# New engine orders, PSUM banks and drain engines, and fewer idle matmuls, in an 8-core audio tower kernel

### What does this kernel compute?

```python
def reference(x, ...):                      # x: (32, 250, 128)
    h = batch_norm(conv3(sign(x), sign(kernel)))        # (32, 248, 64)
    a = layernorm(h)
    a = layernorm(a) * g1 + b1                          # attention, inner norm
    q, k, v = split(a @ qkv_w + qkv_b)
    p = softmax(q @ k.T + rel_bias[n, m]) * scale       # 248 x 248 per row
    h = h + layernorm((p @ v) @ proj_w + proj_b) * g2 + b2
    f = layernorm(h)
    gates = softmax(top2(f @ Wg.T + bg))                # 8 experts, 2 chosen
    return h + sum(gate[e] * (relu(f @ W1[e].T + b1[e]) @ W2[e].T + b2[e]) for e in range(8))
```

### What was edited?

All the calls of each engine's list are put in a new order, and with them the bank of each product and the counts in `ORDER`. Before, 24 idle matmuls open the kernel and 24 stand between stages, 14 of them before the second row's `z_T` and ten after it. After, 20 open it and 15 stand between stages, all in front of or at the second row's `z_T`. In the TensorE list all of the first layer stands before the second, but for `w2(0)`. Some drains change engine: VectorE takes `z_T_out(1)`, `keys_out(0)`, `centre_ffn(2)` and `centre_ffn(3)`, GpSimd takes all the `residual`s and all the `add_last`, and part of `add_products` change places. Names that move are the same functions. The diff, with most of `BANKS` and `ORDER` left out:

```diff
--- before.py
+++ after.py
@@ -44,37 +44,37 @@
 
 
 BANKS = [
-    "rows conv3 v1_0 k3_1 s6 pT5 w1_1 gate0_1 xT2 gate2_0 w1_36 w1_27 w1_18 cT2 last0 w1_41 last3".split(),
...
+    "rows zT0 v1_0 k2_0 s4 pT5 v3_0 gate0_0 w1_5 w1_27 w1_31 w1_45 w1_23 w1_40 y6 out2".split(),
...
 ]
 
 
 ORDER = {
-    "normalise_in": "0 1 3 2",
-    "stats": "0.0 0.1 0.2 0.3 1.0 2.0 1.3 1.2 2.3 1.1 2.2 2.1",
...
-    "exps": "1 0 7 6 5 4 2 3",
...
+    "normalise_in": "0 1 2 3",
+    "stats": "0.0 0.1 0.2 0.3 1.0 2.0 1.1 1.2 2.1 2.2 1.3 2.3",
...
+    "exps": "1 0 3 2 5 4 6 7",
...
+    "combine": "0 1 2",
 }
 
 
@@ -329,7 +329,7 @@
                     dst = w1_sb[C * e2:C * e2 + C, :, :].rearrange("p (r k) n -> p r (k n)", k=2)[:, pairs, :]
                     sp.dma_start(dst, src).then_inc(s_w1[i], 16)
             sp.dma_start(w2_sb[:], w2T).then_inc(s_w2, 16)
-            combine_broadcast(0); combine_broadcast(1); combine_broadcast(2); store(0); store(2); store(1); store(3)
+            combine_broadcast(0); combine_broadcast(1); combine_broadcast(2); store(1); store(2); store(0); store(3)
             sp.wait_ge(s_out, 2 * 16 * NB)
 
 
@@ -555,19 +555,19 @@
                                             id_twice, start=False, stop=(j == NJ - 1))
                 fills(last, f"out{b}")
 
-            keep_busy(psum[USE["inv"][0]], 24)
+            keep_busy(psum[USE["inv"][0]], 20)
             pe.wait_ge(s_const, 1)
             pe.wait_ge(s_part, 16)
             pe.wait_ge(s_chan, 16)
-            row_spread(); conv(0); inv_rows(); shift(0); qkv_weights(warm=4); conv(1, warm=6); value_weights()
-            shift(1); conv(2); attn_weights(); conv(3); z_T(0); shift(2); shift(3); keys(0, warm=1); values(0)
-            scores(0, warm=3); z_T(1); values(1, warm=6); z_T(3); prob_T(1); z_T(2); prob_T(0); keys(1); keys(3)
-            keys(2); values(3); values(2); scores(3); scores(2); attend(0); prob_T(7); scores(1); prob_T(6); prob_T(5)
-            prob_T(4, warm=1); attend(3, warm=2); prob_T(2); prob_T(3, warm=1); attend(2); x_T(0); attend(1); w1(0)
-            w1(2); w1(6); gate(0); w2(0); w2(1); x_T(3); x_T(2); w1(4); w1(16); gate(2); x_T(1); comb_T(0); w1(18)
-            gate(1); w1(8); w1(13); w1(15); w1(10); w1(9); w1(12); w1(11); comb_T(1); comb_T(2); w2(4); w2(5); w2(2)
-            w2(6); w2_last(0); w2(9); w1(14); w1(20); w1(22); w2_last(2); w2(8); w2(10); w2_last(1); w2_last(3)
-            out_all(0); out_all(2); out_first(3); out_all(1); out_last(3)
+            row_spread(warm=1); conv(0, warm=1); inv_rows(warm=2); shift(0); conv(1, warm=1); conv(2, warm=2)
+            shift(1); shift(2); qkv_weights(warm=2); conv(3, warm=1); shift(3); attn_weights(warm=1); z_T(0, warm=2)
+            value_weights(); z_T(1, warm=2); keys(0); values(0); values(1); keys(1); scores(0); z_T(2); z_T(3)
+            scores(1); keys(2); keys(3); values(2); prob_T(1); prob_T(0); scores(2); prob_T(3); attend(0); prob_T(2)
+            scores(3); prob_T(5); prob_T(4); attend(1); attend(2); prob_T(7); prob_T(6); values(3); x_T(0); attend(3)
+            w1(0); gate(0); w1(4); w1(2); x_T(2); x_T(1); w2(0); w1(6); gate(1); w1(13); w1(14); comb_T(0); x_T(3)
+            w1(15); w1(16); w1(18); w1(22); comb_T(1); gate(2); w1(12); w1(11); w1(8); w1(10); w1(9); w1(20)
+            comb_T(2); w2(5); w2_last(1); w2(2); w2(1); w2(4); w2(6); w2(9); w2(8); w2(10); w2_last(2); w2_last(0)
+            w2_last(3); out_all(1); out_all(2); out_first(3); out_all(0); out_last(3)
 
 
         @block.scalar
@@ -663,15 +663,15 @@
                 act.dma_start(out_rows[b][HANKEL_ROWS:T], o_sb[b][HANKEL_ROWS:T]).then_inc(s_out, 16)
 
             act.wait_ge(s_part, 16)
-            row_spread_out(); inv_rows_out(); qkv_weights_out(); centre_in(0); attn_weights_out(); z_T_out(0)
-            centre_in(1); keys_out(0); values_out(0); centre_in(3); z_T_out(1); exps(1); exps(0); z_T_out(3)
-            z_T_out(2); prob_T_out(0); keys_out(1); values_out(3); values_out(2); exps(7); exps(6); exps(5); exps(4)
-            prob_T_out(7); prob_T_out(6); exps(2); prob_T_out(4); exps(3); prob_T_out(5); centre_ffn(0); prob_T_out(3)
-            prob_T_out(2); x_T_out(0); centre_ffn(3); relu(1); relu(5); relu(4); centre_ffn(2); relu(13); gate_exp(0)
-            centre_ffn(1); x_T_out(3); relu(12); relu(8); relu(33); relu(32); comb_T_out(0); gate_exp(2); relu(37)
-            relu(17); relu(27); gate_exp(1); relu(30); relu(31); relu(21); relu(19); relu(18); relu(25); comb_T_out(1)
-            comb_T_out(2); relu(29); relu(28); relu(40); relu(41); relu(45); relu(44)
-            store_last(0); store_last(2); store_last(1); store_last(3)
+            row_spread_out(); inv_rows_out(); centre_in(0); qkv_weights_out(); centre_in(1); centre_in(2); z_T_out(0)
+            attn_weights_out(); centre_in(3); values_out(0); keys_out(1); z_T_out(2); z_T_out(3); exps(1); exps(0)
+            keys_out(2); exps(3); prob_T_out(0); keys_out(3); exps(2); values_out(2); exps(5); exps(4); prob_T_out(2)
+            prob_T_out(5); prob_T_out(4); exps(6); exps(7); centre_ffn(0); prob_T_out(7); prob_T_out(6); values_out(3)
+            x_T_out(0); centre_ffn(1); relu(0); relu(1); gate_exp(0); relu(8); relu(4); x_T_out(1); relu(5); relu(13)
+            relu(12); relu(27); gate_exp(1); relu(28); comb_T_out(0); relu(26); relu(29); relu(30); relu(33); relu(37)
+            relu(45); comb_T_out(1); gate_exp(2); relu(22); relu(23); relu(17); relu(21); relu(20); comb_T_out(2)
+            relu(41)
+            store_last(1); store_last(2); store_last(0); store_last(3)
 
 
         @block.gpsimd
@@ -715,10 +715,10 @@
             nc.gpsimd.memset(ones[:], 1.0)
             nc.gpsimd.memset(half[:], -0.5).then_inc(s_const, 1)
             pool.wait_ge(s_const, 1)
-            bn_powers(); residual(0); power(LN_IN, 0); power(LN_IN, 1); power(LN_IN, 3); power(LN_IN, 2)
-            power(LN_ATTN, 0); power(LN_FFN, 0); power(LN_ATTN, 3); power(LN_ATTN, 2); power(LN_FFN, 3)
-            power(LN_ATTN, 1); power(LN_FFN, 2); power(LN_FFN, 1); add_products(1); add_products(2); add_last(2)
-            add_products(5)
+            bn_powers(); residual(0); power(LN_IN, 0); residual(2); power(LN_IN, 1); power(LN_IN, 2); residual(3)
+            power(LN_IN, 3); residual(1); power(LN_ATTN, 0); power(LN_FFN, 0); power(LN_ATTN, 1); power(LN_ATTN, 2)
+            power(LN_FFN, 2); power(LN_FFN, 1); power(LN_ATTN, 3); power(LN_FFN, 3); add_products(0); add_products(1)
+            add_last(1); add_products(4); add_last(2); add_last(0)
 
 
         @block.vector
@@ -787,6 +787,9 @@
                 wait_filled(dve, name)
                 drains(nc.vector.tensor_scalar(dst, src, sign, add, ALU.mult, ALU.add), name)
 
+            def z_T_out(b):
+                drain(f"zT{b}", zT[b][:], product(f"zT{b}")[:, 0:T], -1.0, 1.0)
+
             def keys_out(b):
                 for j in range(NJ):
                     drain(f"k{b}_{j}", kk[b][:, j * T:(j + 1) * T], product(f"k{b}_{j}")[:, 0:T])
@@ -802,12 +805,6 @@
 
             def x_T_out(b):
                 drain(f"xT{b}", xT[STEP_OF[b]][:, row_columns(b)], product(f"xT{b}")[:, 0:SEQ], -1.0)
-
-            def residual(b):
-
-                wait_drained(dve, f"conv{b}")
-                wait_drained(dve, "rows")
-                nc.vector.tensor_tensor(hb[b][:], h[b][:], by_row(ln2b, NJ), ALU.add).then_inc(s_hb, 1)
 
             def ln_source(i, b):
                 if i == LN_ATTN:
@@ -850,8 +847,8 @@
                 nc.vector.tensor_tensor(centred[i // 2][b][:], by_tile(mv[i][b][:, :, 0], C), src, ALU.subtract
                                         ).then_inc(s_ctr[i][b], 1)
 
-            def centre_in(b):
-                centre(LN_IN, b, h[b][:])
+            def centre_ffn(b):
+                centre(LN_FFN, b, h2[b])
 
             def normalise_in(b):
                 dve.wait_ge(s_ctr[LN_IN][b], 1)
@@ -1031,14 +1028,6 @@
                     one, other = acc[i - 1], prod[first + 2]
                 nc.vector.tensor_tensor(acc[i][:], one[:], other[:], ALU.add).then_inc(s_acc[i], 1)
 
-            def add_last(b):
-
-                s, cols = STEP_OF[b], row_columns(b)
-                dve.wait_ge(s_acc[2 * s + 1], 1)
-                wait_drained(dve, f"last{b}")
-                nc.vector.tensor_tensor(total[b][:], acc[2 * s + 1][:, cols], prod[PAIRS * s + PAIRS - 1][:, cols], ALU.add
-                                 ).then_inc(s_total[b], 1)
-
             def finish_half(b):
 
                 wait_filled(dve, f"out{b}")
@@ -1056,31 +1045,31 @@
                     dve.wait_ge(s_half[b], 1)
                     drains(nc.vector.tensor_tensor(o_sb[b][:], halves[:, :, 1, :], o_half[b][:], ALU.add), f"out{b}")
 
-            bn_variance(); projection_stats(); bn_offsets(); projection_moments(); ln_addend(); projection_centred()
-            kernel_signs(); sign(0); bn_shifted(); bn_gains(); bn_shifts(); bias_stats(); ln_matrix(); conv_out(0)
```

(57 more changed lines are left out.)

### What does the profiler show before the change?

How to read it: one execution, slowest core, us unless ns; L and a number is a source line. 1 busy time by engine, 2 the same in 40 slices (tenths; PEclk the granted TensorE clock), 3 DMA queues, 4 the chain that set the end, 5 groups by cost and what they waited for, 6 DMA issues and landing times.

```text
span 62.9 us, 1493 instructions; the slowest of 8 cores (60.1 to 62.9 us)
## 1 busy us (share of the span) xinstructions
PE 57.0 (91%) x435; PEld 38.4 (61%) x435; DVE 43.6 (69%) x229; ACT 33.0 (52%) x101; POOL 13.3 (21%) x24
## 2 busy tenths in 40 slices
PE   5999999999999999999999999999999969999200
PEld 3675788856876997896698344433536436677100
DVE  0074495789869889999899989998032477699600
ACT  2600360689759993399989769960000099500000
POOL 2030052434000444664300000000030016063000
PEclk9999999999999999999999999999999999999965
DMA  0788987200000000000000015300068994000222
GB/s 0 184 138 228 221 175 195 109 16 0 0 0 0 5 0 0 10 0 0 5 0 0 5 37 162 124 10 15 0 149 252 233 237 98 0 0 0 48 65 59
DMA packets 4127, 4.37 MB, mean 70 GB/s; under 512 B 618, under 2 KB 3992, under 8 KB 4120
## 3 DMA queue, kind: packets, MB, share of 16 engines
q1 hardware_dynamic: 3768, 4.02, 26.0%
q10 hardware_dynamic: 352, 0.27, 1.3%
HBM read 4.00 MB, written 0.29 MB: 68 GB/s over the span
## 4 chain that ended last, share of the span: by engine, by line
PE 82%; ACT 4%; DVE 4%; issue 2%; ACTq 1%; DVEq 0%
PE bank L518 21%; PE bank L504 20%; PE bank L343 13%; PE bank L460 6%; ACT hid L657 4%; PE bank L442 3%; PE bank L449 3%; PE bank L402 2%; PE bank L423 2%; PE bank L432 2%; PE bank L408 2%; PE bank L470 2%; DVE prod L1017 2%; PE bank L415 1%; DVE o L1057 1%
## 5 line engine op out<-in xcount | busy, mean ns | idle before, releaser
L657 ACT ACTIVATE hid<-bank,part 128x248 f32<-128x248 f32 (+1 forms) x36 | 16.2, 534 | 8.7 <-PE bank L504 8.5
L504 PE MATMUL bank<-xT,w_sb 64*128 64x248 f32 (+1 forms) x96 | 15.2, 452 | 0.7 <-issue 0.6
L518 PE MATMUL bank<-hid,w_sb 128*64 128x248 f32 (+1 forms) x104 | 14.2, 424 | 0.0
L504 PEld LDWEIGHTS bank<-xT,w_sb 64*128 64x128 f32 x96 | 8.8, 186 | 5.7 <-issue 3.0
L682 POOL TENSOR_TENSOR rstd<-vin,half 124x2 f32<-124x2 f32 x12 | 8.4, 709 | 14.8 <-DVE vin L844 8.1
L518 PEld LDWEIGHTS bank<-hid,w_sb 128*64 128x64 f32 x104 | 7.2, 137 | 6.2 <-issue 3.9
L343 PE MATMUL bank<-const-bfloat16-1.0 128*128 128x256 bf16 x48 | 9.1, 340 | 0.8 <-PEq L1124 0.8
L1009 DVE SCALAR_TENSOR_TENSOR prod<-bank,part,cbc 128x248 f32<-128x248 f32 (+1 forms) x9 | 4.9, 558 | 4.0 <-PE bank L518 2.7
L343 PEld LDWEIGHTS bank<-const-bfloat16-1.0 128*128 128x128 bf16 x48 | 5.6, 122 | 2.6 <-issue 0.7
L1000 DVE TENSOR_SCALAR hid<-bank,part 128x248 f32<-128x248 f32 (+1 forms) x12 | 6.9, 599 | 0.4 <-PE bank L504 0.3
L592 ACT ACTIVATE centred<-h,mv 124x64 f32<-124x64 f32 x14 | 4.1, 350 | 1.1 <-DVE mv L831 1.1
(11 more groups left out here) (110 smaller groups left out, 76.8 us busy)
## 6 DMA issues: line engine op xcount, KB each, us to landing
cbc<-c_dram SPq DMA_DIRECT2D x8, 124.0 KB, 4.0
cbc<-c_dram SPq DMA_DIRECT2D x4, 248.0 KB, 5.1
w_sb<-in_w1T SPq DMA_DIRECT2D x4, 128.0 KB, 3.5
w_sb<-in_w2T SPq DMA_DIRECT2D x1, 512.0 KB, 5.4
x_in<-in_x SPq DMA_DIRECT2D x4, 125.0 KB, 4.4
out<-o SPq DMA_DIRECT2D x4, 56.0 KB
part<-in_by_part ACTq DMA_DIRECT2D x1, 206.0 KB, 3.3
hankel<-in_table_rev SPq DMA_DIRECT2D x1, 108.9 KB, 4.5
```

Of the source, the lines that this page charges most:

```text
L504: last = nc.tensor.matmul(product(name)[:, cols], w1_sb[half_rows(e2), slot, :], xT[s][half_rows(e2), :], start=True, stop=True)
L518: last = nc.tensor.matmul(ps[C * e2:C * e2 + C, 0:cols.stop - cols.start], w2_sb[:, 2 * pair + e2, k, :], hid[2 * (SLOTS * s + slot) + e2] ...
L657: last = nc.scalar.activation(hid[2 * (SLOTS * s + slot) + e2][:], product(name)[:, cols], ACT.Relu, bias=b1_sb[:, unit:unit + 1])
```

### How long did it take before?

| what | before |
|---|---|
| time, median of 3 runs | 64.6 us (64.23 to 65.14) |
| profiled execution, its own time | 64.69 us |
| span of its slowest core (5); all cores | 62.9 us; 60.1 to 62.9 us |
| busy: PE, PEld | 57.0 us (91%), 38.4 us (61%) |
| busy: DVE, ACT, POOL | 43.6 us (69%), 33.0 us (52%), 13.3 us (21%) |
| chain of waits, share by engine | PE 82%, ACT 4%, DVE 4%, issue 2% |
| idle matmuls (L343) | x48, 9.1 us busy, 340 ns mean |
| first layer (L504), second layer (L518) | x96, 15.2 us; x104, 14.2 us |

### What happened to the run time?

Run time went down by 3.7%.

The kernel after took 62.0 us (61.97 and 62.01) where no core stands out; the ratio to the kernel before is 0.963, with a 95% interval of 0.953 to 0.974. Six runs of the kernel before, taken with these, had a median of 64.64 us (63.97 to 65.18).

A forecast was written before the change was run, and what follows sets the result against it. The prediction took TensorE to bound nearly the whole span; 64.6 us before, minus 0.9 in front, plus 0.9 for crowded drains, minus 0.5 for the gap, gave 64.1 us, with a range of 62.8 to 65.7 us.

The forecast's parts named there:

- in front: Everything before the feed-forward stage: about 0.4 us left from the opening plus 0.5 us from ten idle matmuls, 0.9 us earlier.
- crowded drains: Feed-forward stage: six bank drains move into a stretch where VectorE and ScalarE were already busy and stall TensorE, 0.9 us lost.
- Opening: Kernel start: four fewer idle matmuls, 0.213 us each, let the first real product start 0.85 us earlier.
- Four idle matmuls ahead of the first `shift`: Before the first `shift`: four new idle matmuls cost 0.44 us, leaving about 0.4 us of the opening's gain.
- Ten idle matmuls gone from the attention stage: After the second row's transpose: ten idle matmuls disappear, about 1.1 us at most; half counted as they filled waits, 0.5 us gained.
- Gap behind the late groups: Feed-forward stage: the 0.59 us gap in front of the late first-layer products goes; 0.5 us counted back.
- Tail: End of the kernel: keeps its depth, no gain or loss charged.

### Why was the prediction wrong?

The forecast was 64.1 us, in a range of 62.8 to 65.7, from -0.9 us in front, +0.9 us for crowded drains in the expert stage and -0.5 us behind them. The kernel takes 62.0 us when all cores start well and about 68 us when one does not. The main cause of the gain is the new lists, not the shorter opening: with the opening put back to 24 idle matmuls, and nothing else changed, the kernel took 62.19 us against 64.18, and no stretch but the opening differed from the full change. Inside them the place of one call decides: with the transpose of the gates of rows 1 and 2 put back behind the first layer the kernel took 64.43 us. The main cause of the long runs is the shorter opening.

The step that failed first is the charge for crowded drains: the expert stage was to lose 0.9 and win back 0.5 us, and it won 1.15 us. Step by step:

- **Opening.** The prediction took 24 idle matmuls at 0.213 us each as the fact of one kernel and subtracted four, 0.85 us. Only three fewer stand ahead of the first real product, as one of the new ones precedes it, and cores that keep the 0.213 us to the end start it at 5.35 instead of 5.99 us, 0.64 us earlier. That the slowest cores of the two traces are 0.85 us apart (4.97 and 5.82 us) is luck: the one after the change doubled its rate at 4.5 us, the one before it only at the end of its opening. For the 0.213 us are the half rate, 1.2 GHz, and the cores of one execution rise to 0.107 us at different times, before the change at 3.5 to 4.1 us on five cores, and at the end of the opening or in the first product behind it on three. The step that failed here was to price the four matmuls only as time, not as what keeps TensorE at work until the rate has doubled. The kernel before with 20 instead of 24 had two to four cores at 66.7 to 69.6 us in three of four runs, and on such a core TensorE ran at half rate until 20.3 us, and the first layer started 26.2 us instead of 19.65 us behind the first real product. The full change had cores of 65.6 us or more in four of six runs; with 24 idle matmuls it had none in five, nor had twelve runs of its variants with 24. That the cores of the full change itself ran at half rate is inferred from that trace, as none of its long runs was profiled.
  The Trainium skill, TensorE: Matmul & The Clock Gate, section "Part 1: The HAM clock gate", says that the array is at half its clock by default, is released by activity, and that the point of release varies from run to run. The traces agree, with releases at 3.5 to 6.7 us on most cores and at 19.9 and 20.3 us on two, and they vary between the cores of one run as well.
- **Four idle matmuls ahead of the first `shift`.** Charged with 0.44 us. One of them belongs to the opening above. The row spread to the first transpose grew by 0.1 us at the least, and by 0.3 us on the slowest core. Right in direction.
- **Ten idle matmuls gone from the attention stage.** Credited with 0.5 us. Without them before took 0.9997 of its time: their worth is nothing. The stretch from the first row's transpose to the first layer still lost 0.95 us, 14.20 to 13.25 us on every core, and the prediction had no term for it. Fourteen idle matmuls took 1.88 us of this stretch before the change and two take 0.23 us after it, while the real products with their waits grew from 12.32 to 13.02 us: the new order leaves less to be filled. The gain is not the relief of VectorE by the moved additions: with three of 0.29 us put back on VectorE the stretch stayed 13.2 us. What the traces show is the order, with the second row's transpose 0.8 us behind the first instead of 2.4 (11.69 after 10.89 us, against 13.85 after 11.44). That this is the cause is argued by exclusion; no run swapped it alone, and none tested the other moved drains or the four idle matmuls ahead of the second row's transpose.
- **Crowded drains.** Charged with 0.9 us, and this step failed in sign. The expert stage up to the end of the second layer got shorter, 30.77 to 30.44 us on most cores and 31.58 to 30.43 between the slowest ones. With nearly all of the first layer ahead of the second and only the gates of rows 1 and 2 late, it took 30.55 us, still no longer than before. With two first-layer groups put back behind second-layer products it took 33.21 us. The prediction looked at how busy the draining engines were in those windows, and not at what each drain holds up: right behind a late first-layer group stands a second-layer product that needs it. It also took both draining engines for nearly idle from 45 us on, which holds up to 48 us alone: ScalarE was busy all of 51 to 54 us, with the late groups.
- **Gap behind the late groups.** Credited with 0.5 us. It was worth 0.8 us on the slowest core, 0.4 on one other, and nothing on the remaining six, which had 30.76 to 30.78 us. After the change the stage takes 30.43 to 30.45 us on all eight. Before it, on the slowest core, TensorE's weight load for a late first-layer product waited 1.0 us for VectorE to weigh a product, and VectorE had waited 0.7 us for the gates.
- **What carries the new expert stage**, and the prediction did not see, is the transpose of the gates of rows 1 and 2. The change moves it from about 41.1 us into the first layer, to 35.6 us. With that one call put back behind the first layer the kernel took 64.43 us, 1.013 of before: all of the gain was gone, with VectorE 3.26 us idle for the broadcast from DRAM. Before the change the late first-layer groups, at 49.1 to 52.7 us, stood where these gates came back, from 50.1 us on; that they hid the transfer is read from those times, and no run tested it. A second layer in one piece needs the gates early.
  The Trainium skill, DMA: Bandwidth & Descriptors, section "Latency and other measured facts", says that most of a DMA's fixed cost of about 2 us is the receipt from the memory written. The durations here are of that size, though no row shows the receipt by itself: 7.8 and 15.5 KB of gates took 1.4 to 3.7 us to land in DRAM, before the broadcasts of 3.1 to 5.9 us could begin.
- **Tail.** Said to keep its depth, and it did: 5.85 and 5.77 us on the slowest cores.

So the mechanism that the forecast charged, drains, was the wrong one; the sum missed 0.6 us in front (-1.5 us instead of -0.9) and 1.55 us in the expert stage (-1.15 us instead of +0.4), both on the same side.

### What carries over to other kernels?

Read the opening of every core, not only of the slowest: idle matmuls whose spacing halves at a different moment on each are there for the latest core, and taking off a few bought some tenths of a us here and cost 6 on a core that missed. When a stage is put in a new order, follow the longest round trip that leaves the chip's engines, here gates to DRAM and back, and ask whether it still starts early enough; it mattered more than the busy shares of the draining engines. The ten idle matmuls that stood where TensorE waited anyway cost nothing, and taking them out brought nothing.

### What did the runs show of the hardware that was not expected?

- With 20 idle matmuls at the opening of before, the granted clock in the profile stood at 1.00 on core 3 in all windows up to 24 us, while its idle matmuls of 256 columns came 0.213 us apart up to 20.3 us, which is 1.2 GHz, half of full speed. That column does not show this halving; the spacing of equal matmuls does.
- Of four cores of that execution that left the opening at the half rate, with TensorE hardly ever idle, two stayed there until 19.9 and 20.3 us and two rose before 6.0 us. What decides it stays open.
- The eight cores went through the expert stage within 0.02 us of each other in after, but the last 4.7 to 5.8 us, which end with the stores, differed by up to 1.1 us, as they did in before (4.8 to 5.9 us). That hides a part of what the opening brings: four idle matmuls moved the latest row spread by 0.85 us and the time by about 0.2.
